# An attention and feed-forward kernel: the beginning dealt out anew, and slot 3 of the last batch normalised as tokens

**Profiler page.** One profiled execution on the slowest core, in us unless ns is written; L12 is line 12 of the kernel. 1 busy time (PEld: TensorE's weight loads), 2 busy tenths in 40 slices (PEclk: granted clock), 3 DMA queues, 4 the chain that ended last, 5 costly groups with the idle time before them and its releaser, 6 DMA issues.

```text
span 737.7 us, 12339 instructions
## 1 busy us (share of the span) xinstructions
PE 665.9 (90%) x4445; PEld 157.8 (21%) x4445; DVE 660.5 (90%) x829; ACT 596.0 (81%) x1137; POOL 222.7 (30%) x370
## 2 busy tenths in 40 slices
PE   8888899999999999999899999999899998899931
PEld 2311122221111121222211221222211121122220
DVE  4689799999999999999999999999999999996387
ACT  5767688888888888898888888898888888889910
POOL 4941610311012415450142414450142113330513
PEclk9969999999999999999999999999999999999965
DMA  3163003333041103342061103342051100000401
GB/s 89 46 168 78 13 16 101 101 75 86 16 116 51 30 16 102 101 101 59 16 144 52 31 16 102 101 100 60 17 116 52 44 2 17 16 16 17 122 21 29
DMA packets 35720, 45.30 MB, mean 61 GB/s; under 512 B 7774, under 2 KB 17893, under 8 KB 35660
## 3 DMA queue, kind: packets, MB, share of 16 engines
q1 hardware_dynamic: 35084, 44.38, 22.6%
q10 hardware_dynamic: 576, 0.14, 0.1%
HBM read 21.77 MB, written 22.74 MB: 60 GB/s over the span
## 4 chain that ended last, share of the span: by engine, by line
PE 46%; DVE 43%; issue 5%; ACT 3%; POOL 3%; POOLq 0%; DVEq 0%; ACTq 0%
DVE neg_max L987 35%; PE psum L572 18%; PE psum L625 17%; PE psum L609 4%; ACT probs L940 2%; PE psum L641 2%; DVE stats L1033 1%; PE psum L661 1%; PE psum L681 1%; PE psum L689 1%; DVE amax L1056 1%; POOL res L1487 1%; PE psum L650 1%; DVE shift_turned L995 1%; DVE moments L1039 0%
## 5 line engine op out<-in xcount | busy, mean ns | idle before, releaser
L987 DVE TENSOR_REDUCE neg_max<-psum 128x1 f32<-128x1024 f32 x488 | 577.4, 1216 | 31.0 <-PE psum L572 26.1
L940 ACT ACTIVATE probs<-psum 128x512 f32<-128x512 f32 x1024 | 533.6, 607 | 84.4 <-PE psum L609 84.0
L609 PE MATMUL psum<-q_stack,k_stack 53*128 53x512 bf16 x1024 | 332.4, 388 | 2.1
L572 PE MATMUL psum<-k_stack,q_stack 51*128 51x512 bf16 x976 | 292.5, 386 | 34.5 <-DVE neg_max L987 21.0
L625 PE MATMUL psum<-probs,v_stage 128*32 128x512 f32 x2048 | 274.9, 609 | 1.0 <-ACT probs L940 0.8
L572 PEld LDWEIGHTS psum<-k_stack,q_stack 51*128 51x128 bf16 x976 | 56.5, 95 | 348.7 <-DVE neg_max L987 279.5
L1342 POOL TENSOR_TENSOR shift_parts<-neg_max,zeros 128x16 bf16<-128x16 f32 x31 | 6.8, 220 | 346.3 <-DVE neg_max L987 346.0
L609 PEld LDWEIGHTS psum<-q_stack,k_stack 53*128 53x128 bf16 x1024 | 71.6, 94 | 84.3 <-ACT probs L940 78.9
L625 PEld LDWEIGHTS psum<-probs,v_stage 128*32 128x32 f32 x2048 | 40.5, 108 | 71.6 <-issue 55.6
L1370 POOL TENSOR_TENSOR v_stage<-v_full,bias_all 128x32 f32<-128x32 f32 x128 | 27.3, 254 | 0.0
L853 ACT ACTIVATE rest<-psum 128x1024 bf16<-128x1024 bf16 (+2 forms) x6 | 4.5, 743 | 25.2 <-PE psum L672 25.2
(11 more groups left out here) (123 smaller groups left out, 364.1 us busy)
## 6 DMA issues: line engine op xcount, KB each, us to landing
head_outputs<-heads_sb SPq DMA_DIRECT2D x32, 256.0 KB, 2.0
q_stack<-query_rows SPq DMA_DIRECT2D x30, 192.0 KB, 3.9
k_stack<-key_rows_scratch SPq DMA_DIRECT2D x30, 192.0 KB, 5.5
query_rows<-q_parts SPq DMA_DIRECT2D x18, 256.0 KB
key_rows_scratch<-k_parts SPq DMA_DIRECT2D x18, 256.0 KB
x_res<-in_x SPq DMA_DIRECT2D x4, 512.0 KB, 6.9
xT<-in_xt SPq DMA_DIRECT2D x3, 512.0 KB, 5.1
numer<-head_outputs SPq DMA_DIRECT2D x3, 512.0 KB, 4.8
```

The lines of the kernel that those rows point to most:

```text
L572: mm = nc.tensor.matmul(max_slot(k)[:, kh, :], q_stack[rows, slot, head // 2, q0:q0 + 128], k_stack[rows, slot, head // 2, kh * 512:(kh + ...
L609: nc.tensor.matmul(ring(b, h, "exp", 2 * k + n), k_stack[rows, slot, head // 2, kt * 128:(kt + 1) * 128], q_stack[rows, slot, head // 2, q ...
L940: nc.scalar.activation(probs[:, k, n, :], ring(b, h, "exp", 2 * k + n), ACT.Exp)\
L987: nc.vector.tensor_reduce(neg_max[:, h % 2, column:column + 1], max_slot(k), op=ALU.max, axis=AX.XY, negate=True).then_inc(max_taken, 1)
```

**Timings so far.**

- median of 3 runs: 738.35 us (738.33 to 740.17)
- the profiled execution: 739.49 us, span 737.7 us
- TensorE (PE) busy: 665.9 us, 90% of the span
- VectorE (DVE) busy: 660.5 us, 90%
- ScalarE (ACT) busy: 596.0 us, 81%
- GpSimd (POOL) busy: 222.7 us, 30%
- row maxima on VectorE, 488: 577.4 us, 1,216 ns each
- exponentials on ScalarE, 1,024: 533.6 us, 607 ns each

**Reference program.**

```python
def layer(x, Wq, bq, Wk, bk, Wv, bv, Wo, bo, weight, bias, delta_w, delta_act):
    # 16 heads of 8; alibi has one slope per head, times the key's position
    q, k, v = ((x @ W.T + b).reshape(B, L, 16, 8) for W, b in ((Wq, bq), (Wk, bk), (Wv, bv)))
    scores = einsum('bqhd,bkhd->bhqk', q, k) / sqrt(8) + alibi[None, :, None, :]
    out = einsum('bhqk,bkhd->bqhd', softmax(scores), v).reshape(B, L, 128)
    x = layernorm(x + out @ Wo.T + bo)
    x_q = mxfp4_pseudo_quant(x, delta_act)        # blocks of 32, scale a power of two, 4-bit levels
    w_q = mxfp4_pseudo_quant(weight, delta_w)
    return layernorm(x + x_q @ w_q.T + bias)
```

**Modification.** At the beginning, the masked middle parts of stacks 3 to 7 move from GpSimd to ScalarE, and the placing of stacks 3 to 5 and the second negated key row from GpSimd to VectorE; GpSimd keeps the placing of the last two and splits the first shift, which VectorE did. The projections of queries, keys and values stand two steps earlier in the lead.

At the end, the heads of slots 0 to 2 are loaded a half at a time during the last two halves, and VectorE inverts their sums and multiplies there. Slot 3 is no longer sent to memory: TensorE transposes its heads into tokens, VectorE inverts one sum for each token and head and multiplies, TensorE turns the result back, and VectorE (first half) or ScalarE (quarters) copies it into place. The first half's projection stands in the last half, at k = 8. Banks 0 and 1 are used for it, so the ring of score banks has five of them instead of six. The scaling of the feed-forward weights on GpSimd stands one half earlier.

```diff
-ROW_BANKS = [0, 2, 1, 0, 1, 0, 1, 0]
-FIRST_ROWS = 3
-STACKS_IN_LEAD = {1: 5, 4: 6, 6: 7}
-QUERIES_IN_LEAD, KEYS_IN_LEAD, VALUES_IN_LEAD = {9: 0, 10: 1}, {12: 0, 13: 1}, {16: 0, 18: 1}
+ROW_BANKS = [0, 2, 1, 0, 2, 1, 0, 1]
+PLACED_BY_VECTOR = 6
+STACKS_IN_LEAD = {1: 5, 3: 6, 5: 7}
+QUERIES_IN_LEAD, KEYS_IN_LEAD, VALUES_IN_LEAD = {7: 0, 8: 1}, {10: 0, 11: 1}, {14: 0, 16: 1}
...
-OUT_BANKS = 6
+OUT_BANKS = 5
+EARLY_ROWS = (SLOTS - 1) * HPS * HD
+SLOT_STEPS = [(FIRST, "inverse"), (FIRST, "attended"), (FIRST, "placed"), (LATE1, "inverse"), (LATE1, "attended"),
+              (LATE2, "inverse"), (LATE2, "attended")]
...
-    return j % OUT_BANKS - 2
+    return j % OUT_BANKS - 1
...
+            def load_early_heads(n):
+
+                cols = slice(n * HALF, (n + 1) * HALF)
+                sp.wait_ge(heads_saved[n], 16 * (SLOTS * B - 1))
                 sp.wait_ge(tail_g, g_tail(B - 2, "rounded"))
-                rows = heads_dram[B - 1, 0:SLOTS - 1, :, LATE_TOKENS].rearrange("s (h r) t -> (s h) r t", r=VW)
-                sp.dma_start(denom[0:LATE_ROWS, LATE_TOKENS], rows[:, HD:2 * HD, :]).then_inc(last_sums_loaded, 16)
-                sp.dma_start(numer[0:LATE_ROWS, LATE_TOKENS], rows[:, 0:HD, :]).then_inc(last_numer_loaded, 16)
-
-            def load_late_heads():
-                sp.wait_ge(heads_saved[1], 16 * SLOTS * B)
-                rows = heads_dram[B - 1, SLOTS - 1, :, LATE_TOKENS].rearrange("(h r) t -> h r t", r=VW)
-                sp.dma_start(denom[LATE_ROWS:128, LATE_TOKENS], rows[:, HD:2 * HD, :]).then_inc(last_sums_loaded, 16)
-                sp.dma_start(numer[LATE_ROWS:128, LATE_TOKENS], rows[:, 0:HD, :]).then_inc(last_numer_loaded, 16)
+                rows = heads_dram[B - 1, 0:SLOTS - 1, :, cols].rearrange("s (h r) t -> (s h) r t", r=VW)
+                sp.dma_start(denom[0:EARLY_ROWS, cols], rows[:, HD:2 * HD, :]).then_inc(last_sums_loaded, 16)
+                sp.dma_start(numer[0:EARLY_ROWS, cols], rows[:, 0:HD, :]).then_inc(last_numer_loaded, 16)
...
+                    if own == 0 and part == 2:
+                        place_shift(0, 0)
...
+                    if h == HALVES - 2 and last:
+                        load_early_heads(0)
                     if h == HALVES - 1 and last:
                         load_residual(B - 1, B - 1, ALL)
-                        load_heads(FIRST, B - 1, LAST_TILES[FIRST])
-                        load_early_heads()
+                        load_early_heads(1)
...
             def project_out(r, dst, tiles):
 
-                if isinstance(r, int) and r >= FIRST:
-                    pe.wait_ge(tail_v, v_tail(r, "attended"))
+                if r == FIRST:
+                    pe.wait_ge(early_done, 2)
+                    pe.wait_ge(slot_done, slot_step(FIRST, "placed"))
+                elif r > FIRST:
+                    pe.wait_ge(early_done, 4)
+                    pe.wait_ge(slot_copied, r - FIRST)
                 else:
                     pe.wait_ge(tail_g, g_tail(r, "attended"))
                 for n, t in enumerate(range(*tiles)):
                     mm = nc.tensor.matmul(dst[:, n * 128:(n + 1) * 128],
                                           numer[:, t * 128:(t + 1) * 128], wT[:, 3, :], start=True, stop=True)
                 mm.then_inc(o_ready, 1)
+
+            def turn_heads(h, bank, rounds):
+
+                pe.wait_ge(heads_copied, (B - 1) * HALVES + h + 1)
+                for r in rounds:
+                    for t in range(*LAST_TILES[r]):
+                        cols = slice(t % (KT // 2) * 128, (t % (KT // 2) + 1) * 128)
+                        mm = nc.tensor.transpose(psum[:, bank, cols], heads_sb[:, h % 2, cols], idf[:, :])
+                    mm.then_inc(heads_turned, 1)
+
+            def turn_back(r, bank):
+
+                pe.wait_ge(slot_done, slot_step(r, "attended"))
+                for t in range(*LAST_TILES[r]):
+                    cols = slice(t % (KT // 2) * 128, (t % (KT // 2) + 1) * 128)
+                    mm = nc.tensor.matmul(psum[EARLY_ROWS:128, bank, cols], slot_tokens[:, t, :], idf[:, :],
+                                          start=True, stop=True)
+                mm.then_inc(slot_back, 1)
...
             for m in range(LEAD):
+                if m == 2:
+                    pe.wait_ge(rows_left, 5)
                 if m == 8:
-                    pe.wait_ge(rows_placed_g, 3)
+                    pe.wait_ge(rows_placed, 6)
                     pe.wait_ge(k_negated[1], 1)
                 if m == PAIRS:
-                    pe.wait_ge(rows_placed_g, 4)
+                    pe.wait_ge(rows_placed_g, 1)
                 if m == PAIRS + 2:
-                    pe.wait_ge(rows_placed_g, 5)
+                    pe.wait_ge(rows_placed_g, 2)
                 lead_max(m)
                 if m in STACKS_IN_LEAD:
-                    pe.wait_ge(rows_left, STACKS_IN_LEAD[m] - 1)
-                    project_rows(STACKS_IN_LEAD[m])
+                    i = STACKS_IN_LEAD[m]
+                    pe.wait_ge(rows_left, {5: 3, 6: 4, 7: 6}[i])
...
+                        if last and h == HALVES - 1 and k == 3:
+                            turn_heads(HALVES - 2, 0, (FIRST,))
+                        if last and h == HALVES - 1 and k == 5:
+                            turn_back(FIRST, 1)
+                        if last and h == HALVES - 1 and k == 8:
+                            project_out(FIRST, psum[:, 0, :], LAST_TILES[FIRST])
...
-            pe.wait_ge(max_taken, TOTAL_HALVES * PAIRS)
-            project_out(FIRST, psum[:, 0, :], LAST_TILES[FIRST])
             for kt in (KT - 2, KT - 1):
                 weigh_values(B - 1, HALVES - 1, kt)
 
             pe.wait_ge(probs_ready, TOTAL_HALVES * EXPS)
+            turn_heads(HALVES - 1, 3, LATE)
             turn_quantised(FIRST, psum[:, 1, :], LAST_TILES[FIRST])
+            turn_back(LATE1, 4)
+            turn_back(LATE2, 7)
             linear(FIRST, psum[:, 2, :], LAST_TILES[FIRST])
-            project_out(LATE1, psum[:, 3, :], LAST_TILES[LATE1])
+            project_out(LATE1, psum[:, 5, :], LAST_TILES[LATE1])
             project_out(LATE2, psum[:, 6, :], LAST_TILES[LATE2])
-            turn_quantised(LATE1, psum[:, 4, :], LAST_TILES[LATE1])
-            linear(LATE1, psum[:, 5, :], LAST_TILES[LATE1])
-            turn_quantised(LATE2, psum[:, 0, :], LAST_TILES[LATE2])
-            linear(LATE2, psum[:, 1, :], LAST_TILES[LATE2])
+            turn_quantised(LATE1, psum[:, 0, :], LAST_TILES[LATE1])
+            linear(LATE1, psum[:, 3, :], LAST_TILES[LATE1])
+            turn_quantised(LATE2, psum[:, 7, :], LAST_TILES[LATE2])
+            linear(LATE2, psum[:, 4, :], LAST_TILES[LATE2])
...
+                if m == 1:
+                    row_mids(3)
+                if m == 2:
+                    row_mids(4)
+                    row_highs(5)
+                if m == 4:
+                    row_mids(5)
+                    row_highs(6)
+                if m == 6:
+                    row_mids(6)
+                    row_highs(7)
+                if m == 8:
+                    row_mids(7)
...
-            for r, bank in ((FIRST, 1), (LATE1, 4), (LATE2, 0)):
+            copy_xqT(FIRST, psum[:, 1, :], LAST_TILES[FIRST])
+            for r in LATE:
+                a, z = LAST_TILES[r]
+                act.wait_ge(slot_back, r - FIRST + 1)
+                cols = slice((a - KT // 2) * 128, (z - KT // 2) * 128)
+                nc.scalar.activation(numer[EARLY_ROWS:128, a * 128:z * 128], psum[EARLY_ROWS:128, (4, 7)[r - LATE1], cols],
+                                     ACT.Identity)\
+                    .then_inc(slot_copied, 1)
+            for r, bank in ((LATE1, 0), (LATE2, 7)):
                 copy_xqT(r, psum[:, bank, :], LAST_TILES[r])
...
+            def early_inverse(n):
+
+                dve.wait_ge(last_sums_loaded, 16 * (n + 1))
+                cols = slice(n * HALF, (n + 1) * HALF)
+                nc.vector.reciprocal(denom[0:EARLY_ROWS, cols], denom[0:EARLY_ROWS, cols]).then_inc(early_done, 1)
+
+            def early_attended(n):
+
+                dve.wait_ge(last_numer_loaded, 16 * (n + 1))
+                dve.wait_ge(early_done, 2 * n + 1)
+                cols = slice(n * HALF, (n + 1) * HALF)
+                nc.vector.tensor_tensor(numer[0:EARLY_ROWS, cols], numer[0:EARLY_ROWS, cols], denom[0:EARLY_ROWS, cols],
+                                        ALU.mult).then_inc(early_done, 1)
+
+            def slot_heads(r, bank):
+
+                a, z = LAST_TILES[r]
+                first = a % (KT // 2) * 128
+                return psum[:, bank, first:first + (z - a) * 128].rearrange("p (n r) -> p n r", r=VW)
+
+            def slot_inverse(r, bank):
+
+                a, z = LAST_TILES[r]
+                dve.wait_ge(heads_turned, 1 if r == FIRST else 3)
+                nc.vector.reciprocal(slot_inv[:, a * HPS:z * HPS].unsqueeze(2), slot_heads(r, bank)[:, :, HD:HD + 1])\
+                    .then_inc(slot_done, 1)
+
```

(211 more changed lines are left out.)

**Predicted.** The prediction took VectorE's row maxima and TensorE's score products to bound the unchanged middle; the end costs 2.2 us and the beginning gives 2, so no change: 738.5 us, range 734.5 to 741.5.

**Effect.** The kernel now needs 0.72% more time.

| | before | after |
|---|---|---|
| median of 13 executions each | 739.40 us (737.59 to 741.33) | 742.99 us (742.12 to 747.79) |
| ratio of the times | | 1.0072, 95% interval 1.0055 to 1.0089 |
| span of the profiled execution | 737.7 us | 741.2 us |

The kernel is slower: by 0.7% in the mean, and by 0.5% (3.6 us) by the medians. Of its 13 executions seven took 742.12 to 742.99 us and six 744.73 to 747.79; the traced one took 742.97, so what the longer ones do differently was not seen and stays open.

The account below looks back on a forecast made before the run.

Parts of the forecast that it names:

- VectorE waits for the slot ahead of the statistics, which then begin at about 693: Start of the last half: VectorE waits for slot 3's transposes, so the previous batch's second statistics move from 684.47 to 693.
- the forecast's 16.7: End: the forecast start of the previous batch's second statistics, 693 us, counted from the end of the last maximum.
- The first half starts 3.4 us later, 2.4 by the order and 1 by the late shift: End: first residual at 703.8 instead of 701.40 us by VectorE's order, plus 1 us for the last half's shift.
- the forecast's own clock time (703.8 plus 1): End: first residual at 693 plus 10.8, which is 703.8 us, with 1 us added for the last half's shift.
- GpSimd's bias addition is the last thing that the residual waits for: End: the first residual needs GpSimd's bias addition, so its time was taken from the end of that addition.
- 10.8: End: us from the statistics' start to the end of GpSimd's bias addition, 11.6 before, without 0.87 of waiting.
- The late shift costs 1 us: Last half: the early inverse stands before the transposition of that half's shift, for which 1 us was added.
- The late quarters save 1.2 us before their second residual: End, late halves: they lose inverses but gain transposes and a copy, 1.2 us off before the second residual.
- The beginning gives 2 us: Beginning: GpSimd's serial placing (2.28 us) and the first shift's split on VectorE (1.97 and more) go; only 2 us return.
- the estimate that only the alternation between ScalarE and VectorE limits the gain: Beginning: five more ScalarE copies and three more VectorE subtractions, alternating on every lead product, leave only 2 us of gain.
- The middle is left alone: Middle: VectorE's row maxima and TensorE's score products bound it, and the change leaves them alone.
- +2.2 at the end: End: its total cost of 2.2 us, from a first half 3.4 us later and late halves 1.2 us shorter.

**Why the prediction was wrong.**

The main cause of the slower time is the order of VectorE's list at the end. Three operations on slot 3 (inverse, product, placing) stand at the start of the last half, ahead of the previous batch's second statistics, and hold VectorE until the heads of the half before have been copied, transposed, and transposed back. The statistics begin at 692.62 us. With these three operations moved behind them, and nothing else changed, they begin at 682.45, and the first residual (the addition at which the first half of the last batch goes on) runs at 696.11 instead of 704.80. The profiled span falls from 741.2 to 731.5 us and the median from 742.99 to 736.72, so that the kernel is no longer slower than the one before (ratio 0.9974, interval 0.9948 to 1.0001). The prediction had this order in it. It failed in the sizes of its terms, and the largest miss is at the beginning.

- *VectorE waits for the slot ahead of the statistics, which then begin at about 693.* Right: 692.62. Measured from the end of the last maximum they begin 17.72 us behind it, against the forecast's 16.7 and the 1 us for the late shift, which it added apart. VectorE ran none of the statistics while the slot's copy waited, though their input had been ready since 683.04. The Trainium skill, "PSUM — Partial Sum Buffer", section "Engine vs sequencer instructions", says that the queues of ScalarE, VectorE and GpSimd are strictly first in, first out; the trace agrees.
- *The first half starts 3.4 us later, 2.4 by the order and 1 by the late shift.* The mechanism was right and the size too small: measured from the end of the last maximum, the first residual came 4.80 us later (29.90 against 25.10). That the forecast's own clock time (703.8 plus 1) was met at 704.80 is luck, as the maxima ended 1.40 us earlier than before. The step that failed is that GpSimd's bias addition is the last thing that the residual waits for. It was through at 703.77; the residual waited for the previous batch's store, issued at 701.47, and ran at 704.80. From the start of the statistics to the end of the bias addition it took 11.15 us, where the forecast had 10.8 (its own rows give 10.7). One of the eight normalisations on GpSimd in that stretch took 0.92 us and the others 0.44 to 0.45; the long one, from 698.37, ran beside VectorE's product of the loaded heads with their inverted sums (698.28 to 698.97).
- *The late shift costs 1 us.* Right: the first scores of the last half waited 1.14 us for its load, and the heads were copied 13.23 us behind the last maximum instead of 12.13.
- *The late quarters save 1.2 us before their second residual.* Wrong: from the end of the first half's quantising to that residual took 5.70 us before (712.57 to 718.27) and 5.76 after (715.98 to 721.74). The inverses there shrank to 0.20 us each, but TensorE took their place: its transposes, the way back (1.92 us), the first half's linear layer (1.46) and the two projections (2.02) follow one another without a gap from 716.03 to 721.70, at a granted clock of 0.50. ScalarE's copies were through at 718.91, ahead of the projections. With the three operations moved, the clock was back at 1.00 for the projections, and the same stretch took about 4.8 us.
- *The beginning gives 2 us.* Wrong, it lost 2.06. The step that failed is the estimate that only the alternation between ScalarE and VectorE limits the gain. It left out that the projections of queries moved to lead steps 7 and 8, ahead of the next lead products in TensorE's list, where they wait for the banks of the last two row stacks. TensorE stood still for 1.19 and 1.46 us, and VectorE for 3.64 us at the tenth maximum. TensorE's granted clock fell from 1.00 to 0.50, the lower of its levels of 2.4 and 1.2 GHz, and stayed there from 26 to 32 us. With the projections at their old steps the clock stayed at 1.00 and the first main maximum came at 43.03 us, 1.68 earlier than before the change. So the new deal itself was worth about what was forecast.
- *The middle is left alone.* Wrong, it became 3.46 us shorter. The change also put GpSimd's rounding of the feed-forward weights, and its staging of the values of slots 2 and 3, behind the split of a shift for which VectorE had waited 3.01 us. The prediction overlooked that, and the text on the change names only the scaling, which plays no part; with this work back in its old place the middle takes 631.63 us again.

So a forecast of no change came from adding +2.2 at the end and -2 at the beginning, where the terms were +4.9 and +2.06, and -3.46 in the middle. The beginning was missed by 4.1 us, the middle by 3.5 the other way, and the end by 2.7. The medians (+3.6) agree with the traces (+3.5).

**What to carry to other kernels.**

When work is inserted into an engine's list, look at what stands behind it and who waits for that: here a step that could wait held back statistics on which a store and, through the reuse of its buffer, the next round depended, and moving three operations turned 66.3 us of ending into 57.2. A product moved earlier in TensorE's list has to have its inputs and its bank earlier too, or it blocks what it was moved ahead of. Price every wait that stands before an operation, and not only the one expected to end last: here a store landed 1 us after the addition that the forecast counted on. Part the span at points that both traces have, so that a gain that was not looked for cannot hide a loss.

**What was not expected of the hardware.**

The inverse of 96 x 512 numbers took 3.34 us on VectorE, that of 128 x 512 took 3.35, so the 32 rows left out saved nothing; slot 3's 128 x 16 sums as tokens took 0.26 us. A wait of TensorE in the lead did not only cost its own length: the granted clock was 0.50 behind it, and the two products of a projection took 2.04 us instead of 1.12. Of GpSimd's eight normalisations the one that ran beside VectorE's product of two tensors took 0.92 us, and the others, also those beside VectorE's inverse, took 0.44 to 0.45; with the three operations moved, none ran beside that product and all took 0.45 to 0.46.
